# A graph-convolution and Mamba kernel on one core: the chunk loop written out, the gate's silu taken one chunk later, the folded bias summed on VectorE

## The chip, the cores and the metric

The kernel runs on one core of a Trainium2 chip. The metric is device time in microseconds (us). Before the change it is 4628.81 us, the median of three runs (4627.37 to 4629.73).

## The reference, cut to what matters

```python
def _layernorm(x): ...                       # over the 256 features, eps 1e-5
x = x + adj @ (_layernorm(x) @ gnn_weight) + gnn_bias      # x 8192x256, adj 8192x8192
h = _layernorm(x) @ W_fc1.T + b_fc1                        # 8192x512
xz = h @ W_in.T; u, z = split(xz)                          # 1024 channels each
u = silu(causal_conv4(u, conv_w) + conv_b)
dt, B, C = split(u @ W_xproj.T, [32, 48])                  # 32, 16, 16
delta = softplus(dt @ W_dt.T + b_dt)
h_t = exp(delta_t * A) * h_{t-1} + (delta_t * u_t) * B_t   # 1024 channels x 16 states
y_t = sum over states of h_t * C_t
y = (y + u * D) * silu(z)
out = x + (y @ W_out.T) @ W_fc2.T + b_fc2
```

All arithmetic is float32 apart from a three-way bfloat16 split of B and C.

## The kernel before, in words

**Tiling.** The 8192 tokens are worked in 32 chunks of 256 tokens (`T`), two per step of the outer index `s` (`h` = 0 and 1). Features and channels stand in the 128 partitions, tokens in the free dimension, so the recurrence is one `tensor_tensor_scan` along the tokens. The 1024 channels are 8 tiles (`E`), the 16 states 8 pairs (`PAIRS`): a chunk is 64 units, unit `i` being channel tile `i // 8`, state pair `i % 8`.

**Slots.** Every engine's program is written by hand as 64 slots per chunk. In slot `i`, VectorE (DVE) scans unit `i` (L864) and multiplies unit `i-1` by C (L873); ScalarE (ACT) makes the exponentials of unit `i+3` in PSUM (L608, after a tiny copy of the state, L604, that waits for the product of unit `i-1`); GpSimd (POOL), in even slots, makes the inputs of units `i+4` and `i+5` (L460, and L467 for their first column), and in odd slots adds the halves of a pair of products (L475); TensorE (PE) sums products over the states (L1085) and fills up with the next chunk's share of `adj @ support` (L1065), of which `gnn_schedule` hands out 128 matmuls so that each slot's load comes out level. Between these, tables such as `AT_U`, `AT_C`, `AT_Z` say in which slots the *next* chunk is prepared: layer norm, projections of u (`AT_U`, read by ACT at `AT_UREAD`, L644), convolution (`AT_C`, read at `AT_CREAD`, L650), projections of z (`AT_Z`, read at `AT_ZREAD`, L656), one silu of all of u and one of all of z with a table load on either side (`AT_SILU`, L662 to L665), the projection to dt, B, C (`AT_XP`, read at `AT_XD`, L668; "the raw rows"), its split (`AT_SPLIT`: L678 and L680 on ACT, L487 on POOL), dt (`AT_DT`, L1215, read L693), softplus in four groups (`AT_SP` on ACT L707 to L715, `AT_FIX` on DVE L918, `AT_ADD` on POOL L495, L498, L501), and the spreading of B and C over the partitions from slot 56 on (L1229, read L742). The finished chunk's y is turned back (L1110, `AT_YBACK`), given its skip (L881) and gated (L892) in slots 38 to 41 and, for its last two groups, 3 to 6 of the chunk after.

**Loops.** `iteration(0)` and `iteration(15)` are written out; s = 1 to 14 are a hardware loop (`Fori`) on each of the five queues, so 13 times each queue jumps back, always ahead of a chunk with h = 0.

**Before the chunks**: layer norm and `support` for all tokens, then `W_fc1` is folded into `W_in` and `W_fc2` into `W_out` by matmuls, and `b_fc1` by 64 one-column matmuls (L1048); then PE does all of `adj @ support` for chunk 0 (L1065) and chunk 0 is prepared with no scans beside it.

Of the kernel before, what the change touches and what calls it, by code (L numbers as in the profile page):

```python
# [172 lines left out]
def graph_mamba_program(nc, adj_g, x_tok, x_fm, gnn_w, w_fc1, w_in_t, w_out, w_fc2_t, w_xp_t, w_dt_t,  # L173
# [11 lines left out]
    with ExitStack() as ctx:  # L185
# [24 lines left out]
        xr1, xr2 = xc[:, 0, :], xc[:, 1, :]  # L210
# [85 lines left out]
        silu_done = sem("silu_done")  # L296
# [35 lines left out]
        def _(sp):  # L332
# [87 lines left out]
            with sp.Fori(1, n_sup - 1) as s:  # L420
                iteration(s)
# [6 lines left out]
        def _(pool):  # L428
# [116 lines left out]
        def _(act):  # L545
# [66 lines left out]
            def pieces(s, h, i):  # L612
# [45 lines left out]
                if i == AT_SILU:  # L658
                    act.wait_ge(u_conv, count(s, h, E, E))
                    uu = u[:, h, :, :].rearrange("p a t -> p (a t)")  # L660
                    zz = z[:, h, :, :].rearrange("p a t -> p (a t)")
                    act.activation(uu, uu, ACT.Silu).then_inc(silu_done, 1)  # L662
                    act.wait_ge(z_raw, count(s, h, E, E))
                    act.activation(zz, zz, ACT.Silu).then_inc(silu_done, 1)
                    act.preload_act_table_set("natural_log_exp_and_others")  # L665
# [671 lines left out]
```

## Time and profile before

| | |
|---|---|
| median of three runs | 4628.81 us |
| the profiled execution: its own time | 4634.34 us |
| its span, first to last instruction | 4632.5 us |
| busy share PE / DVE / POOL / ACT | 92 / 87 / 86 / 76% |
| first scan starts at | 318.57 us |
| mean granted TensorE clock | 0.966 of full speed |

The span counts from the first to the last instruction on the core; the execution's own time is 1.84 us longer. A busy share is an average over the whole span; four engines are all near full, so idle time has to be looked at slot by slot.

### The profile page before, as it was taken

What the parts mean: (1) busy time and instruction counts of PE and PEld (TensorE: products, weight loads), DVE (VectorE), ACT (ScalarE), POOL (GpSimd) and SP (SyncE); (2) the same over time, 40 slices, a digit from 0 to 9 for tenths busy, and PEclk for the clock granted to TensorE, in tenths of its full rate; (3) what the DMA queues carried; (4) which work ended last, traced back from release to release, by engine and by line L of the source; (5) the groups of instructions that cost most, each with busy time, mean ns of one, the idle gap of its engine ahead of it and who ended that gap; (6) DMA issues with size and microseconds to landing.
All of it is one profiled execution on the core that took longest, in us unless ns stands there. A gap on an engine that the chain in (4) does not pass through costs nothing.

```text
span 4632.5 us, 86842 instructions
## 1 busy us (share of the span) xinstructions
PE 4277.5 (92%) x22400; PEld 3631.8 (78%) x22400; DVE 4027.3 (87%) x5008; ACT 3542.9 (76%) x9516; POOL 3961.4 (86%) x3339
## 2 busy tenths in 40 slices
PE   7989999999999999999999999999999999999974
PEld 6878888787888878788887878878787887878753
DVE  6029999898998989899998989989898998989998
ACT  2048888787887878788787878878787887878885
POOL 1039999898998989899998989989898998989997
PEclk9899999999999999999999999999999999999976
DMA  6444333344443334343343444333343433334300
GB/s 238 146 151 144 125 126 124 111 151 133 137 133 113 129 113 151 129 142 129 112 130 115 151 127 144 128 110 127 120 148 127 142 128 115 124 124 146 107 1 5
DMA packets 311098, 585.84 MB, mean 126 GB/s; under 512 B 34736, under 2 KB 34992, under 8 KB 309968
## 3 DMA queue, kind: packets, MB, share of 16 engines
q1 hardware_dynamic: 310480, 578.99, 38.1%
q8 instruction: 218, 3.57, 0.3%
q14 instruction: 400, 3.28, 0.2%
HBM read 562.08 MB, written 16.78 MB: 125 GB/s over the span
## 4 chain that ended last, share of the span: by engine, by line
POOL 39%; PE 25%; issue 20%; DVE 8%; ACT 6%; POOLq 1%; DMA 1%; DVEq 0%; ACTq 0%; SPq 0%
POOL bx L460 30%; PE g L1065 8%; DVE hx L864 4%; PE m L1166 4%; PE y L1085 3%; PE m L1193 3%; POOL pr L475 3%; ACT bc L742 3%; POOL delta L495 2%; PE m L1118 2%; ACT hx L608 2%; POOL bx L467 1%; POOL du L501 1%; DVE pr L873 1%; POOL delta L498 1%
## 5 line engine op out<-in xcount | busy, mean ns | idle before, releaser
L864 DVE TENSOR_TENSOR_SCAN hx<-hx,bx 128x512 f32<-128x512 f32 x2048 | 2495.5, 1219 | 167.3 <-ACT hx L608 138.6
L460 POOL TENSOR_TENSOR bx<-du,bc 128x1024 f32<-128x1024 f32 x1024 | 2429.4, 2372 | 64.6 <-DVE hx L864 34.4
L1065 PE MATMUL g<-adj_sb,sup_sb 128*128 128x256 f32 x8192 | 1940.2, 382 | 1.9 <-DVE x1n L853 1.1
L608 ACT ACTIVATE hx<-delta,a_neg 128x256 f32<-128x256 f32 x4096 | 1789.8, 469 | 66.1
L1065 PEld LDWEIGHTS g<-adj_sb,sup_sb 128*128 128x128 f32 x8192 | 1511.3, 192 | 207.0 <-issue 20.6
L873 DVE TENSOR_TENSOR pr<-hx,bc 128x512 f32<-128x512 f32 x2048 | 1376.7, 672 | 125.6 <-PE y L1085 124.6
L1085 PE MATMUL y<-ident,pr 128*128 128x128 f32 x5632 | 781.6, 282 | 149.7 <-POOL pr L475 80.1
L1085 PEld LDWEIGHTS y<-ident,pr 128*128 128x128 f32 x5632 | 683.6, 146 | 253.5 <-issue 96.3
L475 POOL TENSOR_TENSOR pr<-pr 128x512 f32<-128x512 f32 x640 | 813.9, 1272 | 3.0 <-issue 3.0
L604 ACT ACTIVATE state<-hx 128x2 f32<-128x2 f32 x2044 | 336.9, 165 | 459.8 <-DVE pr L873 440.4
L1193 PE MATMUL m<-xc,wc 128*128 128x256 f32 x2048 | 486.0, 380 | 2.8 <-ACT uraw L644 2.8
L1166 PE MATMUL m<-uraw,taps 128*128 128x256 f32 x2048 | 463.3, 378 | 0.0
L1166 PEld LDWEIGHTS m<-uraw,taps 128*128 128x128 f32 x2048 | 384.9, 189 | 53.3
L1193 PEld LDWEIGHTS m<-xc,wc 128*128 128x128 f32 x2048 | 380.2, 191 | 50.2 <-ACT uraw L644 3.4
L742 ACT ACTIVATE bc<-m 128x512 f32<-128x512 f32 x512 | 282.6, 583 | 154.3 <-PE m L1229 154.2
L467 POOL TENSOR_TENSOR bx<-bx,h 128x4 f32<-128x4 f32 x1024 | 220.8, 216 | 147.9 <-POOL bx L460 3.3
L1118 PE MATMUL m<-uraw,wo 128*128 128x256 f32 x1024 | 265.4, 406 | 0.8 <-DVE uraw L892 0.8
L1229 PE MATMUL m<-xs,pick 96*128 96x256 bf16 x1024 | 195.0, 284 | 55.9 <-ACT bc L742 43.5
L446 POOL TENSOR_TENSOR uraw<-uraw,one 128x24 f32<-128x24 f32 x32 | 10.3, 322 | 255.3 <-ACT u L650 255.3
L1118 PEld LDWEIGHTS m<-uraw,wo 128*128 128x128 f32 x1024 | 204.0, 207 | 30.9 <-DVE uraw L892 1.2
L918 DVE SCALAR_TENSOR_TENSOR spw<-spw,spa 128x512 f32<-128x512 f32 x128 | 148.2, 1158 | 68.9 <-ACT spw L714 68.9
L1229 PEld LDWEIGHTS m<-xs,pick 96*128 96x128 bf16 x1024 | 84.5, 101 | 143.0 <-ACT bc L742 121.2
(97 smaller groups left out, 3330.6 us busy)
## 6 DMA issues: line engine op xcount, KB each, us to landing
adj_sb<-adj_g SPq DMA_DIRECT2D x1024, 256.0 KB, 2.8
sup_sb<-support SPq DMA_DIRECT2D x1024, 256.0 KB, 3.3
delta<-x_tok SPq DMA_DIRECT2D x16, 512.0 KB, 3.7
support<-ysb SPq DMA_DIRECT2D x16, 512.0 KB, 2.9
xin<-x_fm SPq DMA_DIRECT2D x32, 256.0 KB, 2.6
out<-ob SPq DMA_DIRECT2D x32, 256.0 KB, 2.0
bc<-w_in_t SPq DMA_DIRECT2D x2, 2048.0 KB, 11.9
bx<-w_out SPq DMA_DIRECT2D x2, 1024.0 KB, 10.2
```

What stands on the lines that cost most here:

```text
L460: pool.tensor_tensor(bx[:, k:k + 2, :].rearrange("p s (a t) -> p (s a) t", a=2), v, bc[:, 0, np_:np_ + 2, :].rearrange("p s (a t) -> p (s ...
L475: pool.tensor_tensor(lo, lo, hi, ALU.add).then_inc(pr_halved, 2)
L604: act.activation(state[:, dl, 2 * nl:2 * nl + 2], last, ACT.Copy).then_inc(st_done, 1)
L608: ins = act.activation(hx_bank[i % HX_RING][:, a * T:(a + 1) * T], delta[:, d, :], ACT.Exp, scale=a_neg[:, n:n + 1])
L742: act.activation(bc[:, w, np_, :], m_bank[in_bank(G_BC + n)][:, :], ACT.Copy).then_inc(bc_done, 1)
L864: dve.tensor_tensor_scan(hx, hx, bx[:, i % BX_RING, :], 0.0, ALU.mult, ALU.add).then_inc(scan_done, 1)
L873: dve.tensor_tensor(pr[:, i % PR_RING, :], hx_bank[i % HX_RING][:, :], bc[:, 1, np_, :], ALU.mult).then_inc(pr_done, 1)
L1065: ins = pe.matmul(g_bank[:, f * T:(f + 1) * T], sup_sb[:, r % RING, kt % KL * F + f * P:kt % KL * F + (f + 1) * P], adj_sb[:, r % RING, kt ...
L1085: ins = pe.matmul(y_bank[:, b * P:(b + 1) * P], pr[:, i % PR_RING, a * T + b * P:a * T + (b + 1) * P], ident[:, :], is_transpose=True, sta ...
L1118: ins = pe.matmul(m_bank[O_BANK][:, f * T:(f + 1) * T], wo[:, d, f * P:(f + 1) * P], y2[:, d, :], start=(n == 0), stop=(d == E - 1), skip_ ...
L1166: ins = pe.matmul(m_bank[in_bank(G_C[g])][:, a * T:(a + 1) * T], taps[:, e * TAPS + j, :], uraw[:, e, j:j + T], start=(j == 0), stop=(j == ...
L1193: ins = pe.matmul(m_bank[in_bank(n)][:, a * T:(a + 1) * T], wc[:, f, e * P:(e + 1) * P], xc[:, f, :], start=(f == 0), stop=(f == FH - 1))
```

## The change

Five things are edited. (1) The hardware loops of PE, DVE, ACT and POOL over s = 1 to 14 become ordinary loops of the program's text, so their code is written out; SP, which issues the transfers, is written out too. (2) The bias fold is summed first on DVE, four operations of 128x2048 into `wsum` (the memory of `du`, free at that time), and PE then needs 16 one-column matmuls instead of 64. (3) `AT_SILU` goes from slot 37 to 33 and there takes u of the next chunk and z of the *current* one, with the same two table loads. (4) Two of the four z projections move from slots 28 and 31 to 32 and 34, the other two from 33 and 35 to 49 and 50, past the projection of the raw rows; that projection and all that follows it (split, dt, softplus of group 0) comes 2 to 4 slots earlier. (5) The remainders of the split get a buffer of their own (`xr`), since `xc` is now read until slot 50.

```diff
-G_U, G_C, G_Z = (2, 3, 5, 7), (4, 6, 8, 10), (9, 11, 12, 13)
-G_XP = 14
+G_U, G_C, G_Z = (2, 3, 5, 7), (4, 6, 8, 9), (10, 11, 13, 14)
+G_XP = 12
...
-AT_Z = (28, 31, 33, 35)
+AT_Z = (32, 34, 49, 50)
...
-AT_ZREAD = (30, 33, 35, 36)
-AT_SILU = 37
-AT_XP = 43
-AT_XD = 47
-AT_SPLIT = 48
-
-
-AT_DT = (50, 51, 13, 16)
-AT_DTREAD = (51, 53, 14, 17)
-AT_SP = (51, 3, 15, 24)
-AT_FIX = (54, 6, 18, 38)
-AT_ADD = (56, 8, 20, 40)
+AT_ZREAD = (36, 37, 51, 53)
+AT_SILU = 33
+AT_XP = 41
+AT_XD = 45
+AT_SPLIT = 46
+
+
+AT_DT = (46, 47, 13, 16)
+AT_DTREAD = (47, 48, 14, 17)
+AT_SP = (48, 3, 15, 24)
+AT_FIX = (51, 6, 18, 35)
+AT_ADD = (53, 8, 20, 37)
...
-        xr1, xr2 = xc[:, 0, :], xc[:, 1, :]
+        xr = sb("xr", [P, 2, T])
+        xr1, xr2 = xr[:, 0, :], xr[:, 1, :]
...
+            def silu_u(s, h):
+
+                act.wait_ge(u_conv, count(s, h, E, E))
+                uu = u[:, h, :, :].rearrange("p a t -> p (a t)")
+                act.activation(uu, uu, ACT.Silu).then_inc(u_silu, 1)
+
+            def silu_z(s, h):
+
+                act.wait_ge(z_raw, count(s, h, E, E))
+                zz = z[:, h, :, :].rearrange("p a t -> p (a t)")
+                act.activation(zz, zz, ACT.Silu).then_inc(z_silu, 1)
...
+                    if i == AT_SILU:
+                        if following:
+                            silu_u(s + h, 1 - h)
+                        silu_z(s, h)
+                        act.preload_act_table_set("natural_log_exp_and_others")
...
-            with act.Fori(1, n_sup - 1) as s:
+            for s in range(1, n_sup - 1):
                 iteration(s)
...
+            dve.wait_ge(w_big, SP_BIG)
+            for k in range(DMT):
+                by = cols[:, C_B1 + k:C_B1 + k + 1]
+                if k == 0:
+                    dve.tensor_scalar(wsum, win[:, k, :], by, None, ALU.mult).then_inc(bias_sum, 1)
+                else:
+                    dve.wait_ge(bias_sum, k)
+                    dve.scalar_tensor_tensor(wsum, win[:, k, :], by, wsum, ALU.mult, ALU.add).then_inc(bias_sum, 1)
...
+                    pe.wait_ge(bias_sum, DMT)
                     for e in range(2 * E):
-                        for k in range(DMT):
-                            ins = pe.matmul(dst[:, e:e + 1], win[:, k, e * P:(e + 1) * P],
-                                            cols[:, C_B1 + k:C_B1 + k + 1], start=(k == 0), stop=(k == DMT - 1))
+                        ins = pe.matmul(dst[:, e:e + 1], wsum[:, e * P:(e + 1) * P], one[:, :], start=True, stop=True)
...
                     if i == AT_Z[g]:
-                        if g == 0:
-                            pe.wait_ge(u_raw, count(s, h, E, E))
-                        elif g == 2:
-                            pe.wait_ge(u_conv, count(s, h, E, E))
+                        if g < 2:
+                            pe.wait_ge(u_conv, count(s, h, E, 6 + 2 * g))
                         else:
-                            pe.wait_ge(z_raw, count(s, h, E, g + 1))
+                            pe.wait_ge(x_read, count(s, h, E, 2 * g - 2))
                         project(G_Z[g], E + 2 * g)
```

How this changes the order on three engines (of the first step in the middle of the program, s = 1; line numbers of the changed kernel are its own, a few higher).

ScalarE, before: from the last read of the convolution (slot 32, L650) to the silu block of slot 37. L604 and L608 are the state copy and the exponentials of one unit, L656 reads z.

```order
L650 ACTIVATE u<-m,cols 128x256 [waits p_mm]
L650 ACTIVATE u<-m,cols 128x256
...
L656 ACTIVATE z<-m,bcin 128x256 [waits p_mm]
L656 ACTIVATE z<-m,bcin 128x256
L604 ACTIVATE state<-hx 128x2 [waits pr_done]
L608 ACTIVATE hx<-delta,a_neg 128x256 [waits st_done]
L608 ACTIVATE hx<-delta,a_neg 128x256
L662 ACT_TABLE_LOAD
L662 ACTIVATE u<-u 128x2048 [waits u_conv]
L664 ACTIVATE z<-z 128x2048 [waits z_raw]
L665 ACT_TABLE_LOAD
```

ScalarE, changed: the same place, where L654 is the last read of the convolution and L608, L612 are one unit's state copy and exponentials.

```order
L654 ACTIVATE u<-m,cols 128x256 [waits p_mm]
L654 ACTIVATE u<-m,cols 128x256
L608 ACTIVATE state<-hx 128x2 [waits pr_done]
L612 ACTIVATE hx<-delta,a_neg 128x256 [waits st_done]
L612 ACTIVATE hx<-delta,a_neg 128x256
L687 ACT_TABLE_LOAD
L687 ACTIVATE u<-u 128x2048 [waits u_conv]
L693 ACTIVATE z<-z 128x2048 [waits z_raw]
L774 ACT_TABLE_LOAD
```

The block now stands right after the exponentials of unit 36, one unit behind the last convolution read, and its z is that of the chunk being scanned.

TensorE, before: slots 27 to 31. L1166 is the convolution (groups 2 and 3 of it), L1193 a projection of z, L1085 the sums that free the ring of products.

```order
L1166 MATMUL m<-uraw,taps 128x256 [waits u_raw,u_conv]
L1166 MATMUL m<-uraw,taps 128x256 x7
L1193 MATMUL m<-xc,wc 128x256 [waits u_raw]
L1193 MATMUL m<-xc,wc 128x256 x3
L1166 MATMUL m<-uraw,taps 128x256 [waits u_raw,u_conv]
L1166 MATMUL m<-uraw,taps 128x256 x7
L1085 MATMUL y<-ident,pr 128x128 [waits y_copied,pr_halved]
```

TensorE, changed: the same place; L1187 is the convolution, L1086 the graph product, L1106 the sums.

```order
L1187 MATMUL m<-uraw,taps 128x256 [waits u_raw,u_conv]
L1187 MATMUL m<-uraw,taps 128x256 x7
L1086 MATMUL g<-adj_sb,sup_sb 128x256
L1187 MATMUL m<-uraw,taps 128x256 [waits u_raw,u_conv]
L1187 MATMUL m<-uraw,taps 128x256 x7
L1106 MATMUL y<-ident,pr 128x128 [waits y_copied,pr_halved]
```

One projection (four matmuls) between the last two convolution groups has become one matmul of the graph product.

GpSimd, before: slots 52 to 57, from the inputs of units 56 and 57 (L460) to the softplus of group 0 (L495, L498, L501).

```order
L460 TENSOR_TENSOR bx<-du,bc 128x1024 [waits scan_done]
L467 TENSOR_TENSOR bx<-bx,h 128x4 [waits bx_raw]
L475 TENSOR_TENSOR pr<-pr 128x2x256 [waits pr_done]
L487 TENSOR_TENSOR xc<-xc 128x256 [waits split]
L460 TENSOR_TENSOR bx<-du,bc 128x1024 [waits scan_done]
L467 TENSOR_TENSOR bx<-bx,h 128x4 [waits bx_raw]
L460 TENSOR_TENSOR bx<-du,bc 128x1024 [waits scan_done]
L467 TENSOR_TENSOR bx<-bx,h 128x4 [waits bx_raw]
L495 TENSOR_TENSOR delta<-delta,spl 128x512 [waits sp_act]
L498 TENSOR_TENSOR delta<-delta,spw 128x512 [waits sp_sum,sp_dve]
L501 TENSOR_TENSOR du<-delta,u 128x512 [waits sp_pool]
```

GpSimd, changed: slots 51 to 54; L491 is the second remainder of the split, L464 and L471 the inputs of units 56 and 57 and then of 58 and 59.

```order
L491 TENSOR_TENSOR xr<-xr 128x256 [waits split]
L464 TENSOR_TENSOR bx<-du,bc 128x1024 [waits scan_done]
L471 TENSOR_TENSOR bx<-bx,h 128x4 [waits bx_raw]
L479 TENSOR_TENSOR pr<-pr 128x2x256 [waits pr_done]
L499 TENSOR_TENSOR delta<-delta,spl 128x512 [waits sp_act]
L502 TENSOR_TENSOR delta<-delta,spw 128x512 [waits sp_sum,sp_dve]
L464 TENSOR_TENSOR bx<-du,bc 128x1024 [waits scan_done]
L471 TENSOR_TENSOR bx<-bx,h 128x4 [waits bx_raw]
L505 TENSOR_TENSOR du<-delta,u 128x512 [waits sp_pool]
```

The remainder now stands ahead of the inputs of unit 56, and two of the three softplus operations ahead of the inputs of unit 58.

## Rows read from the trace of the kernel before

**Rows 1.** The page's first part: busy time (share of the span) and instructions.

```profile
PE 4277.5 (92%) x22400; PEld 3631.8 (78%) x22400; DVE 4027.3 (87%) x5008; ACT 3542.9 (76%) x9516; POOL 3961.4 (86%) x3339
```

**Rows 2.** Windows, L864 alone: length, busy (count), clock, DMA; chunks 0-3, then 3-29.

```profile
428.01:822.54 394.53, 234.14 (x192) 0.99 0.41 133
822.54:4344.92 3522.38, 2027.51 (x1664) 0.98 0.40 129
```

**Rows 3.** Windows from slot 63 to the next chunk's slot 6: boundary without a jump.

```profile
574.54:590.65 16.11, 8.61 (x7) 1.00 0.52 165
```

**Rows 4.** The same windows at the 13 jumps: their sum, and the mean of busy time.

```profile
sum 309.81, DVE 111.57; mean DVE 8.58
```

**Rows 5.** Timeline of TensorE at the second jump: start, length, instruction, [idle before].

```profile
1119.87 1.54 PE L1085 MATMUL y<-ident,pr 128*128 128x128 f32 x6 [5.11 <-issue]
```

**Rows 6.** Timeline of ScalarE, chunk 5, slots 29 to 38.

```profile
1044.18 0.84 ACT L650 ACTIVATE u<-m,cols 128x256 f32<-128x256 f32 x2 [0.39 <-PE m L1166]
...
1050.58 0.88 ACT L608 ACTIVATE hx<-delta,a_neg 128x256 f32<-128x256 f32 x2
...
1058.83 1.28 ACT L662 ACT_TABLE_LOAD   x1
...
1065.15 0.17 ACT L604 ACTIVATE state<-hx 128x2 f32<-128x2 f32 x1
```

**Rows 7.** Timeline of VectorE, chunk 5: product of 32, scans 34, 35, 41, slot 38's L918.

```profile
1049.65 0.69 DVE L873 TENSOR_TENSOR pr<-hx,bc 128x512 f32<-128x512 f32 x1 [1.70 <-PE y L1085]
1050.26 1.22 DVE L864 TENSOR_TENSOR_SCAN hx<-hx,bx 128x512 f32<-128x512 f32 x1
...
1051.98 1.22 DVE L864 TENSOR_TENSOR_SCAN hx<-hx,bx 128x512 f32<-128x512 f32 x1
...
1058.85 1.44 DVE L918 SCALAR_TENSOR_TENSOR spw<-spw,spa 128x512 f32<-128x512 f32 x1
...
1066.26 1.23 DVE L864 TENSOR_TENSOR_SCAN hx<-hx,bx 128x512 f32<-128x512 f32 x1 [0.36 <-ACT hx L608]
```

**Rows 8.** Timeline of TensorE, chunk 5: z projection, then the last convolution group.

```profile
1043.98 1.89 PE L1193 MATMUL m<-xc,wc 128*128 128x256 f32 x8
1045.71 3.62 PE L1166 MATMUL m<-uraw,taps 128*128 128x256 f32 x16
```

**Rows 9.** Windows, scans alone, chunk 29: slots 34 to 42, slots 48 to 63.

```profile
4302.52:4320.84 18.32, 9.77 (x8) 1.00 0.42 136
...
4331.14:4359.92 28.78, 18.33 (x15) 1.00 0.59 184
```

**Rows 10.** Timeline of ScalarE, chunk 5: softplus of slot 51, then the next exponentials.

```profile
1088.84 0.63 ACT L707 ACTIVATE spa<-delta 128x512 f32<-128x512 f32 x1
...
1091.60 0.15 ACT L604 ACTIVATE state<-hx 128x2 f32<-128x2 f32 x1
```

**Rows 11.** Timeline of GpSimd, chunk 5, from slot 53 on.

```profile
1090.24 1.28 POOL L475 TENSOR_TENSOR pr<-pr 128x512 f32<-128x512 f32 x1
1093.17 0.72 POOL L487 TENSOR_TENSOR xc<-xc 128x256 f32<-128x256 f32 x1 [1.65 <-ACT xc L680]
1093.85 2.36 POOL L460 TENSOR_TENSOR bx<-du,bc 128x1024 f32<-128x1024 f32 x1
...
1099.15 1.27 POOL L495 TENSOR_TENSOR delta<-delta,spl 128x512 f32<-128x512 f32 x1
...
1101.91 1.28 POOL L501 TENSOR_TENSOR du<-delta,u 128x512 f32<-128x512 f32 x1
```

**Rows 12.** Around the bias fold: TensorE's timeline, a window of it, VectorE's timeline.

```profile
145.45 23.34 PE L1048 MATMUL m<-cols,bc 128*128 128x1 f32 x128
...
168.65:175.00 6.35, 6.35 (x19) 0.60 0.24 72
...
104.98 0.68 DVE L811 COPY ysb<-y 128x512 f32<-128x512 f32 x1
```

**Rows 13.** All L918: least, median, most (ns).

```profile
L918 DVE SCALAR_TENSOR_TENSOR spw<-spw,spa x128: 668/812/2894, 304.9 to 4569.2; 128x512 f32<-128x512 f32 x128
```

More of the change, by code:

```diff
@@ L51 @@
 G_MEAN, G_VAR = 0, 1
-G_U, G_C, G_Z = (2, 3, 5, 7), (4, 6, 8, 10), (9, 11, 12, 13)
-G_XP = 14
-G_BC = G_XP + 1
+G_U, G_C, G_Z = (2, 3, 5, 7), (4, 6, 8, 9), (10, 11, 13, 14)
+G_XP = 12
+G_BC = G_Z[-1] + 1
 GROUPS = G_BC + 2 * PAIRS
@@ L243, in graph_mamba_program @@
         wout = bx[:, :, :].rearrange("p a t -> p (a t)").rearrange("p (k e) -> p k e", k=DMT)
+        wsum = du[:, :, :].rearrange("p e t -> p (e t)")
         wg = pr[:, 0, :].rearrange("p (f o) -> p f o", f=FH)
@@ L275, in graph_mamba_program @@
         s_stored = [sem("s_stored0"), sem("s_stored1")]
+        bias_sum = sem("bias_sum")
         fold_mm = sem("fold_mm")
@@ L295, in graph_mamba_program @@
         z_raw = sem("z_raw")
-        silu_done = sem("silu_done")
+        u_silu = sem("u_silu")
+        z_silu = sem("z_silu")
         xd_read = sem("xd_read")
@@ L419, in _ @@
             iteration(0, first=True)
-            with sp.Fori(1, n_sup - 1) as s:
+            for s in range(1, n_sup - 1):
                 iteration(s)
@@ L538, in _ @@
             iteration(0)
-            with pool.Fori(1, n_sup - 1) as s:
+            for s in range(1, n_sup - 1):
                 iteration(s)
@@ L657, in pieces @@
                                            bias=bcin[:, E + e:E + e + 1]).then_inc(z_raw, 1)
[L658 to L665, printed above, removed]
                 if i == AT_XD:
@@ L773, in _ @@
                 pieces(0, 0, i)
+                if i == AT_SILU:
+                    silu_u(0, 0)
+                    act.preload_act_table_set("natural_log_exp_and_others")
                 for n in range(2 * PAIRS):
@@ L779, in _ @@
             iteration(0, before=False)
-            with act.Fori(1, n_sup - 1) as s:
+            for s in range(1, n_sup - 1):
                 iteration(s)
@@ L885, in gate @@
                 dve.wait_ge(y_skip, count(s, h, E, 2 * k + 2))
-                dve.wait_ge(silu_done, count(s, h, 2, 2))
+                dve.wait_ge(z_silu, count(s, h, 1, 1))
                 if k == 0:
@@ L905, in pieces @@
                     dve.wait_ge(p_mm, count(s, h, GROUPS, G_MEAN + 1))
-                    if not (isinstance(s, int) and s == 0 and h == 0):
-                        dve.wait_ge(split, count(s, h, SPLITS, 0))
                     m = m_bank[in_bank(G_MEAN)][:, 0:T].unsqueeze(1).to_broadcast([P, FH, T])
@@ L974, in _ @@
             iteration(0, before=False)
-            with dve.Fori(1, n_sup - 1) as s:
+            for s in range(1, n_sup - 1):
                 iteration(s)
@@ L1094, in turn_back @@
                     if following:
-                        pe.wait_ge(z_raw, count(s, h, E, E + 6))
+                        pe.wait_ge(z_raw, count(s, h, E, E + 2))
                     else:
@@ L1099, in turn_back @@
                     if following:
-                        pe.wait_ge(z_raw, count(s, h, E, 2 * E))
+                        pe.wait_ge(z_raw, count(s, h, E, E + 4))
                     else:
@@ L1178, in pieces @@
                     if i == AT_XP:
-                        pe.wait_ge(z_raw, count(s, h, E, E))
-                        pe.wait_ge(silu_done, count(s, h, 2, 1))
+                        pe.wait_ge(u_silu, count(s, h, 1, 1))
+                        pe.wait_ge(z_raw, count(s, h, E, 2))
                         if not (isinstance(s, int) and s == 0 and h == 0):
@@ L1223, in spread @@
                     pe.wait_ge(split, count(s, h, SPLITS, SPLITS))
+                    pe.wait_ge(z_raw, count(s, h, E, E))
                     pe.wait_ge(x_read, count(s, h, E, 4))
@@ L1276, in _ @@
             iteration(0, before=False)
-            with pe.Fori(1, n_sup - 1) as s:
+            for s in range(1, n_sup - 1):
                 iteration(s)
```

## The prediction

> **What bounds the kernel now.** I read the busy shares first: PE 92%, DVE 87%, POOL 86%, ACT 76% [rows 1]. No engine alone is the bound, so I followed DVE, whose scans are the beat of the program, and asked slot by slot what it waits for. A window with scans alone gives the pace: 192 scans from chunk 0 to 3, with no jump back between them, take 394.53 us, 131.5 us a chunk; the 1664 scans that follow, with 13 jumps, take 3522.38 us for 26 chunks, 135.5 us a chunk [rows 2]. The reader should see that the two differ only at the jump: from slot 63 to slot 6 of the next chunk a boundary without a jump takes 16.11 us [rows 3] (the four such boundaries, before chunks 1, 2, 3 and 30, agree within 0.01), the 13 with one 309.81 us, 23.8 us each [rows 4]. There PE stands idle for 5.1 us with nothing of the program to wait for [rows 5]. Inside a chunk DVE loses about 7.5 us in all. The two places that the change touches are slot 33, where the product of unit 32 waits 1.70 us for PE's sums, and slots 38 to 41, where unit 41's scan waits for exponentials that stand behind ACT's silu block [rows 6, 7].
>
> **The change part by part.**
>
> **Written-out loops.** 26 chunks at 131.5 us are 3419.3 us, against 3522.4: **-103.1 us**, 7.9 us a jump. That the written-out form has no such stall elsewhere I take from chunks 0 to 3, and from SP: the boundary before its last written-out step is like the first ones. SP's and the other queues' work stays the same.
>
> **Bias fold.** PE spends 23.2 us on 128 records of one-column matmuls [rows 12], 0.18 us each. 16 matmuls are 32 records, 5.8 us: **-17.4 us**, and all of it is on the path, since only PE works then and the graph product, chunk 0's preparation and the first scan come behind it in its queue. DVE's four sums cost about 2.7 us each if one of 2048 columns is four of 512 (0.68 us for L811), done by 116 us where PE needs them at 145: hidden with 29 us to spare, 11 us if that cover were gone. After the small matmuls the granted clock is 0.60 for 6.35 us [rows 12], which costs 2.5 us; with a fourth of them between nothing and all of it comes back, and I take 1.5. Sum **-18.9 us**.
>
> **Slot 33.** One projection less stands before the last convolution group. That group started at 1045.71 behind it [rows 8]; now it waits for ACT's read of the group before, which ended at 1044.18 + 0.84 = 1045.02 [rows 6]. It starts 0.6 us sooner, and so do the sums and the product of unit 32: **-0.6 us** a chunk. Bounds: 0 and the whole 1.7.
>
> **The silu block in slot 33.** Its length is 1065.15 - 1058.83 = 6.32 us [rows 6], two table loads of 1.28 us and two silus of 1.9. It now starts when unit 36's exponentials end, 1050.58 + 0.88 = 1051.46, which is 1.20 us after unit 34's scan starts. Unit 37's exponentials follow it, 1.11 us from their state copy to the scan they release (1065.15 to 1066.26): its scan starts 1.20 + 6.32 + 1.11 = 8.6 us after unit 34's. By its own work DVE would be there after three units at 1.72 us (1050.26 to 1051.98 [rows 7]) and one correction of 0.6, 5.8 us. So DVE waits **2.9 us** at slot 37. Before, the block was covered by what DVE has in slots 38 to 40: a correction, two skips, two gates. From scan 34 to scan 42 took 18.32 us [rows 9]. Of that the three units, the correction (1.44) and the stall (0.36) [rows 7] are not in the stretch from scan 37 to 42, which leaves 11.4. After: 8.6 + 11.4 = 20.0, **+1.7 us** a chunk. Bounds: nothing, if DVE found other work, and the whole block, +6.3. PE isn't late for it: it reaches its turn-back of slot 38, which now waits for the first z read, within 0.5 us of that read. The u history copy on POOL, moved with the block, finds its input read 4 us earlier.
>
> A table load costs 1283 ns here, and the instruction behind it starts at once: the block's 6.32 us hold both loads. The Trainium skill, "ScalarE: Activation LUTs", section "What ACT_TABLE_LOAD costs", gives about 1.38 us of drain on top for each switch, 2.66 us in all. By that the block would be 9.1 us, the wait 5.7 and the time 87 us longer; the trace has the block whole, and it decides.
>
> **Slots 45 to 63.** Softplus (2.76 us, 1088.84 to 1091.60 [rows 10]) comes in slot 48 right behind both dt reads, and its correction in 51. ACT is then late by some 0.5 us for scan 52, where now scans 54 and 55 lose 0.9. But POOL's order changes. Today it waits 1.65 us for ACT's mask before the second remainder (L487) and then makes two pairs before softplus [rows 11]. Now the remainder is due two units earlier and finds ACT behind its softplus, at 9.8 us after scan 48. From there POOL has remainder 0.7, pair 2.65 (two of them from 1093.85 to 1099.15), halving 1.24, two softplus operations 2.76 (1099.15 to 1101.91) and the pair 58: 19.8 us. DVE reaches scan 58 after 18.3, and waits **1.5 us**. Then ACT's cut-off of slot 55 waits for `du` (1.3 us more), so unit 59's exponentials release its scan at 22.2 where DVE stands at 21.5: **0.7 us**. From unit 60 on ACT, with two B/C reads a slot, sets the pace as today. Scan 63 starts at 29.2 against 28.78 today [rows 9]: **+0.4 us** a chunk. Bounds, from stalls of today that may stay or go: -0.9 and +1.8.
>
> **Sum.** A chunk changes by -0.6 + 1.7 + 0.4 = +1.5 us, for 31 chunks **+46.5 us**. The last chunk, with no silu block today, gets one of z alone, 4.4 us long: +1. 4634.3 - 103.1 - 18.9 + 46.5 + 1.0 = 4559.8. That stands against the profiled execution, which was 5.5 us above the median of the runs; against the median it is **4554 us**.
>
> **The rivals.**
> *The block is covered, or the later part of the chunk gains what it costs* (a chunk stays at 131.5). For it: POOL and PE win lead while DVE waits, and three of today's stalls go. Against: ACT may run only three units ahead, 5.2 us, and the block alone is 6.3. 4554 - 46 = **4508**.
> *DVE's corrections hit GpSimd.* L918 takes 668 ns at the least and 2894 at the most [rows 13], always at the same phases, so something holds it up to 2.2 us. Its slots 51 and 35 meet POOL elsewhere. In slot 35 the silu wait hides it, in 51 it can cost up to 2.2 us a chunk. At 1.5: 4554 + 46 = **4600**. The Trainium skill, "SBUF — State Buffer", section "Who interferes with whom", says that a VectorE instruction with two SBUF inputs and a GpSimd one that reads SBUF block each other for a whole instruction; L918 has two such inputs, so the spread agrees with it.
> *The other side: code supply.* What costs 7.9 us at a jump is instructions that aren't there yet. If written-out code ran dry just as often, once a chunk, there would be 31 such stalls: 4554 + 31 x 7.9 = **4799**; slower than today from ten of them on. Against: four written-out boundaries take 16.1 and no wait in them is of this kind.
> *The jump isn't the cost.* Chunks with h = 0 might be slow by their own order. Then only the branch goes, about 4554 + 102 = **4656**. Against: the boundaries before chunks 2 and 30, h = 0 too, are at 16.11. By the Trainium skill, "Advanced Engine Details and Errata", section "Control Flow Timing", a compare-and-branch is some 108 ns, 1.4 us for 13, which would be this case; the 7.7 us of the boundaries speaks against it.
> *The fold gains nothing*, as the graph product behind it waits for its loads instead: **4573**, inside the range.
>
> **How the numbers follow.** Forecast 0.60, block covered 0.13, corrections 0.16, fold 0.05, code supply 0.04, branch alone 0.02. The predicted time is the forecast's. The range goes most of the way to 4508 and 4600: 4514 to 4596. About 0.2% (9 us) is what a measurement of this kernel tells from no change; only code supply and branch alone lie outside it on the slow side. Faster 0.93, same 0.01, slower 0.06.
>
> **What would show it.** All boundaries from slot 63 to slot 6 within 1 us of 16.1, and no idle PE of 5 us. First scan near 300 us instead of 318.6. A new wait of DVE for ACT's exponentials at scan 37, near 2.9 us, none left at scan 41, scan 34 to scan 42 in 20.0 us. The wait of product 32 near 1.1 us. In the last third a wait for POOL at scan 58 and, from scan 48 to 63, 29.2 us. A chunk of 133.0 us. I would be wrong most likely in the last two, or if PE, idle in slot 38, makes the sums late for slot 44.

## The result and the profile after

The changed kernel takes 4604.61 us (median of four runs, 4602.74 to 4606.35) against 4629.27 of the kernel before on the same chip: ratio 0.9945, with an interval of 0.9927 to 0.9962. It is faster by 25 us where 75 were forecast, and lies 8.6 us above the range.

The first part of the page, as in [rows 1]: TensorE, VectorE and ScalarE have gained one point each, GpSimd has kept its share.

```profile
PE 4282.2 (93%) x22304; PEld 3613.5 (79%) x22304; DVE 4055.5 (88%) x5012; ACT 3521.5 (77%) x9518; POOL 3956.8 (86%) x3339
```

Windows with the scans alone (L888), as in [rows 2, 3, 9]. In order: slot 6 to 32 of chunk 5, slots 34 to 42, slots 48 to 63, slot 63 to the next slot 6, and chunks 3 to 28. Columns: the window and its length, busy time and count, granted clock, DMA share and GB/s.

```profile
976.40:1030.40 54.00, 31.62 (x26) 0.97 0.28 89
1035.12:1055.12 20.00, 9.77 (x8) 1.00 0.54 169
1065.43:1094.33 28.90, 18.30 (x15) 1.00 0.52 166
1094.33:1110.25 15.92, 8.60 (x8) 1.00 0.57 171
692.68:4195.11 3502.43, 2028.86 (x1664) 0.98 0.40 130
```

The boundary is 15.92 us at a place where a loop used to jump, 16.11 in [rows 3] and 23.8 in [rows 4]; slot 34 to 42 takes the forecast 20.00; slot 48 to 63 takes 28.90 where I had 29.2. But 26 chunks take 3502.43 us, 134.7 each, where I had 133.0. What is left over lies in the first row, the stretch that no term of the sum touched. Here it is summed over 24 chunks (4 to 27) from slot 6 to slot 32, of the kernel before:

```profile
sum 1269.44, DVE 757.95; mean DVE 31.58
```

and of the changed kernel:

```profile
sum 1316.35, DVE 758.85; mean DVE 31.62
```

52.89 us became 54.85, with the same time of scans: +1.96 us a chunk, 61 us in all. The 52.89 is a mean over chunks with and without a jump ahead of them; with the loops written out and the fold, and nothing else changed (the second kernel of the experiments), it is 52.65, so the slots and the silu cost 2.20 us a chunk here.

**Where it starts.** VectorE's share of softplus, one instruction per group of channels, is called the correction here. That of group 1 in slot 6 of chunk 5, changed kernel; L940 is L918 of before. Columns: start, length, instruction, and idle time before it in brackets.

```profile
978.12 2.21 DVE L940 SCALAR_TENSOR_TENSOR spw<-spw,spa 128x512 f32<-128x512 f32 x1
```

And GpSimd's inputs of a pair of units at that time:

```profile
977.42 2.37 POOL L464 TENSOR_TENSOR bx<-du,bc 128x1024 f32<-128x1024 f32 x1
979.93 0.47 POOL L471 TENSOR_TENSOR bx<-bx,h 128x4 f32<-128x4 f32 x1
```

The same two instructions in chunk 1 of the kernel before:

```profile
460.83 0.74 DVE L918 SCALAR_TENSOR_TENSOR spw<-spw,spa 128x512 f32<-128x512 f32 x1
```

```profile
460.97 2.82 POOL L460 TENSOR_TENSOR bx<-du,bc 128x1024 f32<-128x1024 f32 x1
```

Before, VectorE comes 0.14 us ahead: its operation takes 0.74 us and GpSimd's 2.82 instead of 2.37. After, it comes 0.70 us behind: it takes 2.21 us and ends 0.54 us after GpSimd's, nearly one length of its own. Of the 32 corrections in slot 6, 30 take 2.0 to 2.5 us. In the kernel before it depends on the chunk: the first chunk aside, 0.7 to 0.9 us where no jump is ahead and 1.75 behind a jump; with the loops written out it is 0.7 to 1.0 in 31 of 32. The Trainium skill, "SBUF — State Buffer", section "Who interferes with whom", says that the two engines share a port, that a VectorE instruction with two SBUF inputs and a GpSimd one that reads SBUF shut each other out, and that the order of issue decides which is blocked; both pairs of rows agree.

**Which of the two moved.** Scan 48 of the chunk ahead, kernel before and changed kernel:

```profile
414.24 1.22 DVE L864 TENSOR_TENSOR_SCAN hx<-hx,bx 128x512 f32<-128x512 f32 x1
```

```profile
931.62 1.22 DVE L888 TENSOR_TENSOR_SCAN hx<-hx,bx 128x512 f32<-128x512 f32 x1
```

From there VectorE reaches the correction after 46.59 us before (460.83 - 414.24) and 46.50 after: no change. GpSimd reaches its inputs after 46.73 us before and 45.80 after. So it is GpSimd that comes 0.9 us earlier, with its new order of the remainder and of softplus.

**What it does next.** x1n is the next chunk's x with the graph product added; TensorE takes its mean first. TensorE's start on that, before (chunk 1):

```profile
467.32 2.05 PE L1134 MATMUL m<-x1n,ones 128*128 128x256 f32 x4 [2.69 <-DVE x1n L853]
```

and after (chunk 5):

```profile
986.08 2.05 PE L1155 MATMUL m<-x1n,ones 128*128 128x256 f32 x4 [4.17 <-DVE x1n L877]
```

TensorE starts 9.68 us after scan 6, 1.5 later than before (8.21), and has stood idle for 4.2 us. Then its clock: granted clock in the window of slots 9 to 12 of chunks 8 and 9, after:

```profile
1389.02:1394.77 5.75, 5.52 (x14) 0.50 0.14 46
1524.61:1530.36 5.75, 5.53 (x24) 0.70 0.12 46
```

and in chunks 5 and 6 of before, the second of which follows a jump:

```profile
1001.16:1006.91 5.75, 5.62 (x32) 1.00 0.18 46
1141.10:1146.85 5.75, 5.62 (x16) 0.53 0.14 47
```

Full speed is 2.4 GHz, and the other level is 1.2: 32 matmuls against 14 in the same time. In the 24 chunks 4 to 27 the changed kernel never kept the full clock after this idle time (0.50 to 0.74 in the first eight), the kernel before in 12. That is also the period of two in the changed kernel: chunks of 134.1 us with 0.70 and of 135.4 with 0.50. The output's product of slot 12 and the sums of slots 25 and 27 then come late.

Where the 2.2 us a chunk go, slots 6 to 32, means of 24 chunks in us:

| | loops and fold | changed | difference |
|---|---|---|---|
| correction of slot 6 | 0.75 | 2.23 | +1.5 |
| VectorE's wait for TensorE in slot 12 | 0.24 | 0.79 | +0.55 |
| the same in slots 25 and 27 | 1.37 | 1.90 | +0.5 |
| correction of slot 18 | 1.56 | 1.23 | -0.3 |

The wait of slot 33 is no part of it: it is 1.16 us, shorter than before (1.67). The same stretch by the granted clock of slots 9 to 12:

| clock in the window | loops and fold | changed |
|---|---|---|
| 1.00 | 51.8 us (7 chunks) | none |
| about 0.7 | 52.8 us (15) | 54.3 us (13) |
| about 0.5 | 54.4 us (2) | 55.5 us (11) |

At one clock the change costs 1.2 to 1.5 us a chunk. The rest, 0.9 by these means, goes with the clock, which falls more often and for longer.

### The profile page after: what moved, and what is told of

It is laid out like the page before. It is cut to its first block, busy times and chain, and to the rows that moved or that the text cites. A ratio compares the mean times of both kernels' runs of the same rounds, so it can differ in the third digit from the quotient of the medians.

```text
span 4601.0 us, 73391 instructions
## 1 busy us (share of the span) xinstructions
PE 4282.2 (93%) x22304; PEld 3613.5 (79%) x22304; DVE 4055.5 (88%) x5012; ACT 3521.5 (77%) x9518; POOL 3956.8 (86%) x3339
## 3 DMA queue, kind: packets, MB, share of 16 engines
q14 instruction: 217, 1.78, 0.1%
## 4 chain that ended last, share of the span: by engine, by line
PE 61%; ACT 15%; POOL 9%; DVE 8%; issue 6%; DMA 0%; DVEq 0%; SPq 0%; POOLq 0%; ACTq 0%
PE g L1086 24%; PE y L1106 9%; PE m L1187 9%; PE m L1212 6%; POOL bx L464 5%; ACT hx L612 4%; ACT bc L750 3%; DVE hx L888 3%; PE m L1139 3%; PE m L1234 2%; PE m L1203 2%; PE m L1249 2%; POOL pr L479 2%; DVE pr L897 2%; PE m L1155 1%
## 5 line engine op out<-in xcount | busy, mean ns | idle before, releaser
L888 DVE TENSOR_TENSOR_SCAN hx<-hx,bx 128x512 f32<-128x512 f32 x2048 | 2496.6, 1219 | 181.3 <-ACT hx L612 136.7
L464 POOL TENSOR_TENSOR bx<-du,bc 128x1024 f32<-128x1024 f32 x1024 | 2417.8, 2361 | 8.8 <-DVE hx L888 5.3
L1086 PE MATMUL g<-adj_sb,sup_sb 128*128 128x256 f32 x8192 | 1936.5, 380 | 1.0 <-DVE x1n L877 1.0
L612 ACT ACTIVATE hx<-delta,a_neg 128x256 f32<-128x256 f32 x4096 | 1789.8, 469 | 66.2
L1086 PEld LDWEIGHTS g<-adj_sb,sup_sb 128*128 128x128 f32 x8192 | 1496.9, 190 | 199.8 <-issue 20.6
L1106 PE MATMUL y<-ident,pr 128*128 128x128 f32 x5632 | 772.3, 280 | 70.8 <-POOL pr L479 65.2
L1106 PEld LDWEIGHTS y<-ident,pr 128*128 128x128 f32 x5632 | 679.3, 145 | 171.5 <-POOL pr L479 74.5
L608 ACT ACTIVATE state<-hx 128x2 f32<-128x2 f32 x2044 | 333.4, 163 | 489.0 <-DVE pr L897 487.6
L1187 PE MATMUL m<-uraw,taps 128*128 128x256 f32 x2048 | 466.6, 380 | 15.8 <-ACT u L654 15.8
L1187 PEld LDWEIGHTS m<-uraw,taps 128*128 128x128 f32 x2048 | 382.3, 189 | 80.0 <-ACT u L654 28.3
L471 POOL TENSOR_TENSOR bx<-bx,h 128x4 f32<-128x4 f32 x1024 | 228.3, 223 | 153.1 <-POOL bx L464 25.2
L1139 PE MATMUL m<-uraw,wo 128*128 128x256 f32 x1024 | 280.4, 423 | 1.0 <-DVE uraw L916 1.0
L1139 PEld LDWEIGHTS m<-uraw,wo 128*128 128x128 f32 x1024 | 215.9, 218 | 36.9 <-DVE uraw L916 1.5
L940 DVE SCALAR_TENSOR_TENSOR spw<-spw,spa 128x512 f32<-128x512 f32 x128 | 170.4, 1331 | 58.2 <-ACT spw L722 58.2
L1155 PE MATMUL m<-x1n,ones 128*128 128x256 f32 x128 | 61.9, 636 | 131.4 <-DVE x1n L877 131.4
```

Source lines behind the costliest of these rows:

```text
L464: pool.tensor_tensor(bx[:, k:k + 2, :].rearrange("p s (a t) -> p (s a) t", a=2), v, bc[:, 0, np_:np_ + 2, :].rearrange("p s (a t) -> p (s ...
L608: act.activation(state[:, dl, 2 * nl:2 * nl + 2], last, ACT.Copy).then_inc(st_done, 1)
L612: ins = act.activation(hx_bank[i % HX_RING][:, a * T:(a + 1) * T], delta[:, d, :], ACT.Exp, scale=a_neg[:, n:n + 1])
L888: dve.tensor_tensor_scan(hx, hx, bx[:, i % BX_RING, :], 0.0, ALU.mult, ALU.add).then_inc(scan_done, 1)
L1086: ins = pe.matmul(g_bank[:, f * T:(f + 1) * T], sup_sb[:, r % RING, kt % KL * F + f * P:kt % KL * F + (f + 1) * P], adj_sb[:, r % RING, kt ...
L1106: ins = pe.matmul(y_bank[:, b * P:(b + 1) * P], pr[:, i % PR_RING, a * T + b * P:a * T + (b + 1) * P], ident[:, :], is_transpose=True, sta ...
```

## The experiments

Ratios are to the kernel before, timed beside each set; its median lay between 4630.62 and 4634.75 us, so a few us between kernels of different sets tell nothing. Kernels "with loops and fold" are the kernel before with its loops written out and the bias summed on VectorE, and nothing else.

**Loops alone, then the fold.** Edit: each `with X.Fori(1, n_sup - 1) as s:` becomes `for s in range(1, n_sup - 1):`; for the second kernel `wsum` and its 16 matmuls as in the change.

> The kernel before with its five hardware loops written out and nothing else. By the prediction's first term: 13 boundaries fall from 23.8 to 16.1 us, -103 us, about 4526. If the written-out loops gained less than that and the boundaries of the changed kernel are short for another reason, it stays above 4545. All theories on the part that missed give the same here; it fixes the base from which they count.

> The kernel before with written-out loops and the bias summed on VectorE, tables of slots and silu as before. By the terms: 4526 - 19 = 4507, and the first scan at 296 to 300 us as in the changed kernel. Then the moved silu and the moved tables together cost 4605 - 4507 = 98 us, 3.1 us a chunk, where I had put 1.5. If it comes out near 4560 instead, the loop or the fold term was too large and the chunk term was right.

4524.90 us (ratio 0.9771, 0.9755 to 0.9787) and 4502.68 us (0.9718, 0.9702 to 0.9734) against 4630.62. The loops bring 105.7 us (103.1 in the sum), the fold 22.2 (18.9). So slots and silu together cost 102 us.

**The silu alone**, with loops and fold.

```diff
-AT_SILU = 37
+AT_SILU = 33
...
+                    if i == AT_SILU:
+                        if following:
+                            silu_u(s + h, 1 - h)
+                        silu_z(s, h)
+                        act.preload_act_table_set("natural_log_exp_and_others")
```

> As the run before it, but with the silu of u of the next chunk and of z of the current chunk in slot 33; all other tables stay (z projections in 28, 31, 33, 35, raw rows in 43, softplus of group 0 in 51). Theory H (GpSimd's phase): the correction of slot 6 is held by GpSimd only because the moved softplus lets DVE wait for GpSimd in slot 58, which puts DVE 0.7 us behind GpSimd at slot 6. Here that is not moved, the correction of slot 6 stays under 1 us, a chunk gets only the wait at scan 37 (+1.7 us from scan 34 to 42): 4507 + 50 = about 4557. Rival S (the silu block itself brings the phase): the correction of slot 6 takes 2.2 us here as well and the time is near 4600.

4637.19 us (1.0013, 1.0004 to 1.0023), 134 us more than without it. The correction in slot 6 stays short (0.83 us on average), but the wait at scan 37 is not as forecast; VectorE in chunk 5:

```profile
1048.49 1.23 DVE L887 TENSOR_TENSOR_SCAN hx<-hx,bx 128x512 f32<-128x512 f32 x1 [4.32 <-ACT hx L611]
```

ScalarE's rows ahead of the block there:

```profile
1040.21 0.84 ACT L659 ACTIVATE z<-m,bcin 128x256 f32<-128x256 f32 x2
1041.06 1.28 ACT L686 ACT_TABLE_LOAD   x1
```

With the old table a z read (slot 33) stands ahead of the block: from scan 34 to scan 37 takes 9.55 us here (1038.94 to 1048.49) and 8.65 in the changed kernel. And the correction stands in slot 38, behind the wait, where the change has it in slot 35, inside it: from scan 37 to 42 takes 12.1 us and 11.4. Together slot 34 to 42 takes 21.6 us: the block costs 1.7 us a chunk with the moved tables and 3.3 without. Another 0.8 us a chunk is lost from slot 48 to 63, where VectorE waits 1.06 us for ScalarE ahead of the correction of slot 54 (0.20 without the silu), and 0.3 from slot 6 to 32. The forecast of 4557 missed by 80 us, as it took over a wait that belongs to another order; as for the distance of the two engines in slot 6, its theory was right.

**The correction one slot earlier**, in the changed kernel.

```diff
-AT_FIX = (51, 6, 18, 35)
+AT_FIX = (51, 5, 18, 35)
```

> The changed kernel with the correction of softplus group 1 one slot earlier (slot 5 in place of 6; the share of the graph product per slot is kept). In the changed kernel this instruction takes 2.2 us in slot 6, since a GpSimd instruction (L464) began 0.7 us ahead of it; one slot earlier it would start within 0.1 us of the end of an L464. Theory H: it takes 0.7 to 1.1 us, x1n is ready 1.1 to 1.5 us sooner, TensorE's idle time ahead of the mean falls from 4.2 to below 3.1 us, a chunk takes 133.0 to 133.6, the time is 4560 to 4575. Rival T (the moved tables, by TensorE's own load from slot 6 to 32): the instruction's length does not matter since TensorE sets the pace there, and the time stays 4605 within 9.

4574.19 us (0.9874, 0.9858 to 0.9891), 30 us less. The correction and TensorE's start in chunk 5:

```profile
973.30 0.94 DVE L940 SCALAR_TENSOR_TENSOR spw<-spw,spa 128x512 f32<-128x512 f32 x1 [0.55 <-ACT spw L722]
```

```profile
981.71 2.05 PE L1155 MATMUL m<-x1n,ones 128*128 128x256 f32 x4 [3.53 <-DVE x1n L877]
```

It meets the last 0.4 us of another GpSimd operation, so it takes 0.94; a new wait of 0.55 us for ScalarE takes part of the gain. The moved tables alone, by more work of TensorE from slot 6 to 32 (rival T), can't explain this; nor has TensorE more work there, 248 matmul records a chunk against 251 in the kernel before.

**x1n one slot earlier**, in the changed kernel and in the kernel with loops and fold.

```diff
-AT_GREAD = 8
+AT_GREAD = 7
```

> The changed kernel with VectorE's read of the graph product (x1n, L877) one slot earlier, slot 7 in place of 8; the correction of slot 6 stays where it is and is still held 2.2 us. If the delay does its harm only through TensorE's start after x1n (theory H, second half), that start comes 1.7 us sooner: its idle time falls from 4.2 to about 2.4 us, the waits of VectorE at slots 12 and 27 shrink by as much, and a chunk gets 1.2 to 1.8 us shorter: 4550 to 4568. If the harm is the 1.5 us that VectorE itself loses in slot 6 (rival V: VectorE has no slack between slots 6 and 33), the time stays at 4605 within 9.

> The kernel before with written-out loops and the bias sum, and x1n read in slot 7. Theory H: TensorE idles 2.7 us for x1n at slot 9 and then sets the pace until slot 33, where VectorE still waits 1.66 us and in slot 27 1.1 us. With x1n 1.7 us sooner a chunk gets 1.0 to 1.7 us shorter than 131.4: 4450 to 4472. Rival V: 4503 within 9. It is also the candidate for a version faster than both.

In the changed kernel: 4563.68 us (0.9847, 0.9831 to 0.9864), 41 less, with the correction still held (2.16 us on average). So most of the delay acts through TensorE's start. In the other: 4514.96 us (0.9741, 0.9725 to 0.9758), not faster but 12 us above the 4502.68 without it. TensorE there, chunk 5:

```profile
974.57 1.10 PE L1143 MATMUL m<-x1n,ones 128*128 128x256 f32 x4 [0.97 <-DVE x1n L863]
...
983.88 1.13 PE L1148 MATMUL m<-spa,ones 128*128 128x256 f32 x4 [2.14 <-ACT spa L630]
```

The wait for x1n has become one of 2.14 us for ScalarE's squares two steps on (0.43 without the edit). VectorE's correction in slot 18 is shorter too (0.68 us, 1.56 without), and yet its waits in slots 25 and 27 grow from 1.37 to 2.5 us: the earlier start is lost again. TensorE idles only 1.0 us ahead of the mean and keeps the full clock in all 24 chunks, 7 of 24 without the edit; even so slots 6 to 32 take 52.76 us, 52.65 without it.

**Silu back in slot 37**, in the changed kernel, still of this chunk's z.

```diff
-AT_SILU = 33
+AT_SILU = 37
-AT_FIX = (51, 6, 18, 35)
+AT_FIX = (51, 6, 18, 38)
-AT_ADD = (53, 8, 20, 37)
+AT_ADD = (53, 8, 20, 40)
```

> The changed kernel with the silu block back in slot 37 and the correction of group 3 back in slot 38 (its two additions in 40), everything else as changed. By the prediction's term for the silu block the wait of 2.4 us at scan 37 goes and one of 0.8 us at scan 41 returns, scan 34 to 42 falls from 20.0 to 18.3: 4605 - 50 = 4555. The stretch from scan 48 on and the held correction of slot 6 stay (they come from the moved tables): if instead they came from the block's place, they go too and the time is near 4510.

4587.16 us (0.9898, 0.9881 to 0.9914): 17 us less, not the 50 forecast. Slot 34 to 42 is 19.64 us, as the gate now waits for the silu of z itself:

```profile
1046.92 0.69 DVE L916 TENSOR_TENSOR uraw<-m,z 128x512 f32<-128x512 f32 x1 [0.88 <-issue]
```

The z silu ends at 1044.94 + 1.89 = 1046.83 on ScalarE, 0.09 us ahead of it; the profile puts the wait down to "issue". The correction in slot 6 stays at 2.2 us: the held correction doesn't come from the block's slot.

**The correction of slot 18 moved**, with loops and fold.

```diff
-AT_FIX = (54, 6, 18, 38)
+AT_FIX = (54, 6, 17, 38)
```

> The kernel before with written-out loops and the bias sum, and the correction of group 2 in slot 17 in place of 18, where it is held to 2.8 us in four chunks of ten. If TensorE sets the pace from slot 9 to 33 (theory H), a shorter correction turns into a longer wait in slots 27 and 33 and the time stays at 4503 within 9. If VectorE's own time counts there (rival V), a chunk gets up to 0.9 us shorter: 4475 to 4485.

4499.57 us (0.9707, 0.9690 to 0.9724), the same as 4502.68. It shows little: in slot 17 the correction takes 1.78 us on average, in 18 it took 1.60, so it was not freed.

**Where the new distance in slot 6 comes from**: the additions of softplus back in slot 56, in the changed kernel.

```diff
-AT_ADD = (53, 8, 20, 37)
+AT_ADD = (56, 8, 20, 37)
```

> The changed kernel with the softplus additions of group 0 on GpSimd back in slot 56 (53 in the changed kernel), so that two pairs of inputs come ahead of them as before the change. Theory H, first half: the wait of 1.4 us for GpSimd at scan 58 goes, VectorE then reaches slot 6 ahead of GpSimd's L464 and its correction there takes under 1 us, TensorE's start after x1n comes 1.5 us sooner; from scan 6 to 32 a chunk gets 1.4 to 2.2 us shorter and from 48 to 63 up to 1.4: 4510 to 4560. Rival P: GpSimd is behind from slot 57 to slot 6 in any order, so the wait only moves to a slot after 58 and the correction in slot 6 still takes 2.2 us: 4590 to 4609.

4606.21 us (0.9937, 0.9921 to 0.9954): the same. My theory fell on this point. The wait at scan 58 goes, but from 60 to 63 four waits for ScalarE come, 1.4 us in sum, and in chunk 5 the correction starts 0.38 us behind GpSimd's L464 (979.06):

```profile
979.44 2.54 DVE L940 SCALAR_TENSOR_TENSOR spw<-spw,spa 128x512 f32<-128x512 f32 x1
```

From the remainder of the split to slot 6 GpSimd has no idle time over 0.5 us in the changed kernel, nor in the one with loops and fold. Its wait for the remainder is 3.25 us in the changed kernel, 1.65 in [rows 11]. Its length isn't what decides: with loops and fold it is 1.6 to 3.7 us from chunk to chunk, and the correction behind it takes 0.7 to 1.0 in each.

**Fewer matmuls of the graph product by slot 33**, with loops and fold, made up for later.

```diff
-        while done < n_mm and total + 0.5 <= target:
+        late = N * min(1, max(0, i - 9) / 16, max(0, 60 - i) / 20) if i >= AT_G else 0
+        while done < n_mm and total + 0.5 <= target - late:
```

> The kernel before with written-out loops and the bias sum, and its 128 matmuls of the graph product handed out so that four fewer have been made by slots 16 to 35, and are made up for from slot 42 to 60. If TensorE sets the pace from its start after x1n to slot 33 (theory H), VectorE's waits in slots 27 and 33 fall by 4 x 0.215 = 0.86 us in sum and so does a chunk: 4503 - 27 = 4476. If what VectorE waits for there is ScalarE's reads or the order alone, the time stays at 4503 within 9.

> The same with eight to nine fewer matmuls of the graph product by slots 23 to 36. Theory H: 1.7 to 1.9 us a chunk, 4503 - 56 = 4447, as long as TensorE's later slots (turning back y at slot 38 and 39, the sums of slots 42 to 60) do not become late; if they do, waits of VectorE for TensorE show after slot 38 and the time lies between 4447 and 4476 or above.

4517.75 us (0.9748, 0.9732 to 0.9764) with N = 5 and 4584.72 (0.9892, 0.9875 to 0.9908) with 10. Both are slower, where a gain of 27 and 56 us was forecast. With 5 the wait of slot 27 falls from 1.11 to 0.26 us as forecast, and comes back in slot 54 (from 0.25 to 1.11 on average). VectorE in chunk 4:

```profile
932.16 0.69 DVE L929 SCALAR_TENSOR_TENSOR spw<-spw,spa 128x512 f32<-128x512 f32 x1 [1.06 <-ACT spw L717]
```

With 10, slots 48 to 63 take 31.2 us, and VectorE comes so late to slot 6 (0.9 us behind GpSimd) that the correction takes 2.00 us on average and TensorE idles 4.0 us, with the old silu and the old tables.

**The order of arrival alone**, with loops and fold: one copy more on VectorE, ahead of the correction or behind it.

```diff
+        pad = sb("pad", [P, 512])
...
+                    if i == 5:      # second kernel: 7
+                        dve.tensor_scalar(pad[:, :], wc[:, 0, 0:512], 1.0, None, ALU.mult)
```

> The kernel before with written-out loops and the bias sum (4503 us), and one copy of 128x512 into an unused tile added on VectorE in slot 5, 0.3 to 0.7 us, so that VectorE comes to the correction of slot 6 that much later; no silu, no table is moved. In that kernel it comes there 0.12 us before GpSimd's L462. Theory A (who comes first holds the other): the correction now finds L462 running and takes 1.9 to 2.6 us instead of 0.75, TensorE's idle time ahead of the mean rises from 2.7 to over 4 us, a chunk gets 2 to 3.5 us longer: 4565 to 4612. Rival (the hold needs something of the moved silu or tables): the copy costs its own length and no more, 4503 to 4530.

> The same copy in slot 7, behind the correction and still ahead of the read for x1n. Theory A: the correction of slot 6 stays at 0.75 us, TensorE starts after x1n later by the copy alone, 4515 to 4540. If a late x1n costs far more than its own delay (TensorE's clock falls after the longer idle time), it goes to 4560.

4595.67 us (0.9914, 0.9897 to 0.9930), +93, and 4541.61 us (0.9796, 0.9780 to 0.9812), +39. With the copy ahead, VectorE:

```profile
978.32 0.63 DVE L969 TENSOR_SCALAR pad<-wc 128x512 f32<-128x512 f32 x1
980.59 2.50 DVE L929 SCALAR_TENSOR_TENSOR spw<-spw,spa 128x512 f32<-128x512 f32 x1
```

GpSimd and TensorE:

```profile
980.19 2.35 POOL L463 TENSOR_TENSOR bx<-du,bc 128x1024 f32<-128x1024 f32 x1
```

```profile
988.84 2.05 PE L1146 MATMUL m<-x1n,ones 128*128 128x256 f32 x4 [5.01 <-DVE x1n L864]
```

With the copy behind the correction, VectorE and GpSimd:

```profile
974.35 0.70 DVE L929 SCALAR_TENSOR_TENSOR spw<-spw,spa 128x512 f32<-128x512 f32 x1
...
978.08 1.04 DVE L969 TENSOR_SCALAR pad<-wc 128x512 f32<-128x512 f32 x1
```

```profile
974.47 2.81 POOL L463 TENSOR_TENSOR bx<-du,bc 128x1024 f32<-128x1024 f32 x1
```

The same code and nearly the same work, and 54 us between them. In the first kernel VectorE comes 0.40 us behind and is held; in the second it comes 0.12 us ahead and GpSimd is held (2.81 in place of 2.35), as it is in the kernel without the copy. The 39 us of the second, just over its forecast, are 1.26 us a chunk, of which the copy itself takes 1.04. This also makes the changed kernel's loss in the kernel without its edits: slot 6 to 32 is 52.65 us with loops and fold, 55.0 with the copy ahead, 54.85 in the changed kernel.

**Both cures in the changed kernel**, `AT_FIX[1] = 5` and `AT_GREAD = 7`.

> The changed kernel with both cures at once: correction of group 1 in slot 5 and x1n read in slot 7. Each alone gave 30 and 41 us. If both act on the one quantity, when TensorE can start after x1n, and TensorE then sets the pace by its own work (theory H), the second adds little: 4555 to 4565. If they are separate losses they add up: 4534.

4555.39 us (0.9830, 0.9814 to 0.9847). 30 and 41 us have become 49: the second adds 8 to 19, closer to one quantity than to two. From slot 63 to slot 32 of the next chunk takes 69.15 us here, 70.76 in the changed kernel and 68.76 with loops and fold, so 0.4 us a chunk is all that the moved tables leave there.

## Why the prediction was wrong

**Right.** The jump's cost: 105.7 us measured, 103.1 in the sum, and no written-out boundary takes more than usual, so neither code supply nor the branch alone holds. "The two differ only at the jump" was not quite so: 100.4 us lie in the 13 boundaries, the rest behind them, where the correction of slot 6 is held too. Slot 33: slot 32 to 34 takes 4.70 us, 5.2 before. The wait of product 32 is 1.16 us. The silu block: slot 34 to 42 takes 20.00, as worked out, with none of the old wait at scan 41; the new one at scan 37 is 2.4 us on average where I had 2.9, since the correction ahead of it takes 1.1 us in place of 0.6. The last third: VectorE waits for GpSimd at scan 58 and for ScalarE at scan 59, and slot 48 to 63 takes 28.9 against 29.2. The three waits in chunk 5:

```profile
1043.77 1.23 DVE L888 TENSOR_TENSOR_SCAN hx<-hx,bx 128x512 f32<-128x512 f32 x1 [1.87 <-ACT hx L612]
...
1085.05 1.23 DVE L888 TENSOR_TENSOR_SCAN hx<-hx,bx 128x512 f32<-128x512 f32 x1 [1.41 <-POOL bx L471]
...
1087.45 1.23 DVE L888 TENSOR_TENSOR_SCAN hx<-hx,bx 128x512 f32<-128x512 f32 x1 [0.59 <-ACT hx L612]
```

But the run with the silu alone shows that the block's 1.7 us hold only together with the moved z projections and the moved correction.

**The fold was mis-sized.** TensorE's row in the changed kernel:

```profile
145.09 3.63 PE L1070 MATMUL m<-one,du 128*128 128x1 f32 x32
```

I took 5.8 us for these 32 records; 23.34 - 3.63 = 19.7 saved, against 17.4. The window behind them:

```profile
148.58:155.26 6.68, 6.68 (x25) 0.74 0.33 86
```

The lower clock still costs 6.68 x 0.26 = 1.7 us there, 2.5 before: 0.8 comes back, where I took 1.5. That makes 20.5 us by the trace. The 22.2 between the two runs and the first scan's 22.2 us (296.3 against 318.6) can't settle the rest: in the 14 kernels that have this fold the first scan starts anywhere from 294.6 to 300.8 us.

**The step that failed** is the sum's "a chunk changes by -0.6 + 1.7 + 0.4". It leaves slots 6 to 32 at nothing, as no edit adds work there, and they took +1.96 us a chunk. With it the account closes: 4554 + 61, less 3 for the fold, 3 for the loops, and 31 times the 0.3 of the last third, gives 4600. From the kernel with loops and fold it closes to within a microsecond: 31 x (2.20 + 1.67 - 0.50 + 0.14 - 0.20) = 102.6 for slots 6 to 32, 34 to 42, 32 to 34, 48 to 63 and the boundary, 101.9 measured. The rival on VectorE's corrections had the mechanism, and with 4600 nearly the time, but the time by luck: I looked for it only in slots 51 and 35, where the change puts a correction. In slot 51 it takes 0.68 us in every chunk. It struck in slot 6, whose correction stays in its slot, since the change moves *when* GpSimd gets there: 0.9 us earlier, and so 0.84 us against VectorE. That I had the spread from 668 to 2894 ns in [rows 13] and the 0.14 us between the two instructions in the trace, and worked out no arrival at slot 6, is the miss. The price was not the 1.5 us of the hold alone, but that with TensorE's late start and lower clock behind it.

**Still open.** That GpSimd's new order brings its 0.9 us is read from the trace, and no run moves it alone: with the additions back in slot 56 VectorE still came 0.38 us behind. The remainder of the split was not moved back by itself. And nothing here shows what decides in which chunks the clock stays full after 2.7 us of idle time.

The version faster than both is the kernel before with written-out loops and the bias sum: 4502.68 us, 0.9718 of before, 102 us under the changed kernel. The correction in slot 17 on top of it (4499.57) makes no difference that can be told.

## What to carry to other kernels

Where an instruction's duration has two clusters in the trace of before, something shares its path: note for each place how far the two engines are apart, and work that distance out anew for every place behind an edit, not only for the edited ones, and for both engines. 0.1 us ahead or 0.4 us behind was worth 1.7 us a chunk here. And in a pipeline where TensorE is 93% busy, put a delay on the account where TensorE next waits for it: a late start at slot 9 was paid again in the clock and at slots 12, 25 and 27.

## What the runs showed of the hardware

A jump back of these long loops costs 7.9 to 8.1 us on the path (105.7 over 13). A 128x512 VectorE operation with two SBUF inputs takes 0.67 us alone and up to 2.9 us when a 128x1024 GpSimd operation of 2.36 us has started ahead of it; in the other order GpSimd's takes 2.82. After 4.2 us without matmuls TensorE's granted clock fell to its lower level for a part of the next 5.75 us in all of 24 chunks. After 2.6 to 3.6 us it stayed full in 12 of 24 chunks of the kernel before; after 2.7 us in 7 of 24 with loops and fold and in none with the silu alone; after 1.0 us in all 24 of the kernel with loops, fold and the earlier x1n. A copy of 0.6 us on VectorE made a kernel 93 us slower in 31 chunks, 3 us each. Two table loads and two silus of 128x2048 follow one another on ScalarE in 6.32 us, 2 x 1.28 and 2 x 1.9, with nothing between them.
